# Global attention of a macaron block: 64-row score products and a weighted sum of four heads at once

**Trace summary.** How to read it: one execution, slowest core, us unless ns; L and a number is a source line. 1 busy time by engine, 2 the same in 40 slices (tenths; PEclk the granted TensorE clock), 3 DMA queues, 4 the chain that set the end, 5 groups by cost and what they waited for, 6 DMA issues and landing times.

```text
span 1548.8 us, 26573 instructions
## 1 busy us (share of the span) xinstructions
PE 1395.5 (90%) x9466; PEld 762.8 (49%) x9466; DVE 1222.2 (79%) x2406; ACT 1004.6 (65%) x2375; POOL 546.5 (35%) x417
## 2 busy tenths in 40 slices
PE   4999899999954789999999999999969999999988
PEld 2777656777623423322333322222336766676665
DVE  7999878999769778776567776655379998799985
ACT  2889839998336334555555555555649997499982
POOL 5777537776245000000000000000057775467761
PEclk9999999999978799999999999999979999999999
DMA  6000000000000000000000100000000000000000
GB/s 198 2 1 2 2 1 1 2 1 1 1 4 1 1 1 1 1 0 1 1 1 0 55 1 0 1 0 1 1 1 2 1 1 1 1 2 1 1 2 28
DMA packets 11721, 12.64 MB, mean 8 GB/s; under 512 B 2941, under 2 KB 10791, under 8 KB 11335
## 3 DMA queue, kind: packets, MB, share of 16 engines
q1 hardware_dynamic: 11527, 10.82, 2.1%
q0 software_dynamic: 64, 0.13, 0.1%
HBM read 9.90 MB, written 1.05 MB: 7 GB/s over the span
## 4 chain that ended last, share of the span: by engine, by line
PE 54%; DVE 24%; issue 10%; ACT 2%; POOL 1%; DVEq 0%; POOLq 0%; ACTq 0%
PE banks L1423 17%; PE banks L1382 9%; PE banks L1407 8%; PE banks L1128 7%; DVE arena L809 5%; DVE arena L815 4%; PE banks L1252 2%; PE banks L1255 2%; PE banks L1124 2%; DVE arena L857 2%; DVE arena L796 2%; PE banks L1264 2%; DVE arena L800 2%; DVE arena L1061 1%; PE banks L1410 1%
## 5 line engine op out<-in xcount | busy, mean ns | idle before, releaser
L1061 DVE TENSOR_REDUCE arena<-banks 128x1 f32<-128x512 f32 (+3 forms) x640 | 369.6, 608 | 178.4 <-PE banks L1382 105.5
L742 ACT ACTIVATE arena<-banks 128x1024 f32<-128x1024 f32 (+3 forms) x320 | 285.9, 896 | 258.9 <-PE banks L1407 162.4
L1423 PE MATMUL banks<-arena 128*16 128x512 f32 (+3 forms) x1280 | 292.0, 535 | 4.6 <-issue 3.4
L415 POOL TENSOR_TENSOR rstd<-mv,nhalf 128x4 f32<-128x4 f32 x12 | 12.2, 1019 | 651.6 <-DVE mv L774 651.6
L1382 PE MATMUL banks<-arena 128*128 128x512 bf16 (+3 forms) x640 | 219.1, 357 | 11.1 <-DVE arena L1061 7.0
L452 POOL TENSOR_TENSOR arena<-arena,nhalf 128x16 f32<-128x16 f32 x64 | 187.3, 2926 | 5.3
L553 ACT ACTIVATE arena<-banks,arena 128x128 f32<-128x128 f32 x512 | 179.8, 377 | 12.4 <-DVE arena L827 11.3
L1407 PE MATMUL banks<-arena 128*128 128x512 bf16 (+3 forms) x640 | 179.3, 351 | 4.2 <-ACT arena L733 4.2
L1382 PEld LDWEIGHTS banks<-arena 128*128 128x128 bf16 x640 | 60.3, 98 | 229.9 <-DVE arena L1061 173.9
L445 POOL TENSOR_TENSOR arena<-arena 128x512 f32<-128x512 f32 x64 | 81.7, 1277 | 191.4 <-DVE arena L800 191.4
L1128 PEld LDWEIGHTS banks<-arena 128*128 128x128 f32 x1024 | 138.8, 196 | 4.8
(11 more groups left out here) (171 smaller groups left out, 2537.1 us busy)
## 6 DMA issues: line engine op xcount, KB each, us to landing
arena<-c_rot SPq DMA_DIRECT2D x1, 2048.0 KB, 8.2
wqkv<-L_ffn_wqkv SPq DMA_DIRECT2D x2, 768.0 KB, 6.9
arena<-c_rot SPq DMA_DIRECT2D x1, 1536.0 KB, 8.6
xm<-L_attn_x SPq DMA_DIRECT2D x2, 512.0 KB, 4.8
out<-xm SPq DMA_DIRECT2D x4, 256.0 KB, 2.3
w<-L_ffn_w SPq DMA_DIRECT2D x2, 341.0 KB
arena<-c_rot SPq DMA_DIRECT2D x1, 512.0 KB, 5.8
xa<-m_factors SPq DMA_DIRECT2D x1, 512.0 KB, 8.0
```

What stands on the lines that cost most here:

```text
L742: sc.activation(pb[:, n % 4, :, 0:w], banks[:, psB[n % 2]:psB[n % 2] + 2, 0:w], ACT.Exp).then_inc(s_b_exp, 1)
L1061: ve.tensor_reduce(mpart[:, 4 * CH[ch][0] + h, k, c:c + 1], ring_bank[ev, n][:, 0:w], AX.X, ALU.max).then_inc(s_a_max, 1)
L1423: last = te.matmul(psum[BC][32 * h:32 * h + VW, lo:512], vv[:, j, 4 * g + h, :], pb[:, n % 4, h % 2, 0:512 - lo], start=j == 0, stop=j == ...
```

**Timings so far.**

- time, median of 3 (lowest to highest): 1550.93 us (1550.87 to 1551.33)
- span of the profiled execution: 1548.8 us
- PE busy, share: 1395.5 us, 90%
- DVE busy, share: 1222.2 us, 79%
- ACT busy, share: 1004.6 us, 65%
- POOL busy, share: 546.5 us, 35%
- L1382, scores for the maxima: 219.1 us, 640 instructions of 357 ns
- L1407, scores for the exponential: 179.3 us, 640 instructions of 351 ns
- the chain that ended last: PE 54%, DVE 24%, issue 10%
- of it L1423, L1382, L1407: 17%, 9%, 8%

**Task.**

```python
def _L0_attn_ref(x, W_DQ, W_UQ, W_DKV, W_UKV, W_QR, W_KR, W_O, q_norm_w, k_norm_w):
    ...
    scale = HD ** (-0.5)
    ...
    q = jnp.concatenate([q_c_norm, q_r], axis=-1)
    ...
    k = jnp.concatenate([k_c_norm, k_r], axis=-1)
    scores = jnp.einsum('bhqd,bhkd->bhqk', q, k) * scale
    causal = jnp.triu(jnp.full((t, t), -jnp.inf, dtype=scores.dtype), k=1)
    attn = jax.nn.softmax(scores + causal, axis=-1)
    ctx = jnp.einsum('bhqk,bhkd->bhqd', attn, v_c)
    out = jnp.einsum('bhtd,od->bhto', ctx, W_O)
    return out.transpose(0, 2, 1, 3).reshape(b, t, d)

x = L0_attn_x
x = x + 0.5 * _L0_ffn_ref(_layernorm(x, axis=-1), ...)
x = x + _L0_attn_ref(_layernorm(x, axis=-1), ...)
x = x + 0.5 * _L0_ffn_ref(_layernorm(x, axis=-1), ...)
```

**Patch.** The keys get the layout of the queries: `kst` holds two heads in 128 rows, without zeros. A and S multiply 64 rows only, rows 0 to 63 for an even head and 64 to 127 for an odd one. The order of the A events within a tile of queries is by key block and then by head, where it was by head and then by key block. A mask is added by two products of 64 rows, each with one half of an identity. V runs once for two S events, with all four heads of the group. GpSimd no longer fills the key stack with zeros, and VectorE copies each tile of keys by one instruction of 128 rows instead of two of 64. Some buffers of the arena move.

```diff
...
         shift = sb("shift", [P, 2, P])
 
 
-        masks = sb("masks", [P, 5, P], bf16)
-        wmask, cmask = masks[:, 0:3], masks[:, 3:5]
+        masks = sb("masks", [P, 9, P], bf16)
+        wmask, half_id = masks[:, 0:3], masks[:, 3:5]
+        cmask = masks[:, 5:9].rearrange("p (a s) k -> p a s k", a=2)
         nhalf = sb("nhalf", [P, 32])
         bd = sb("bd", [P, 4 * P])
         stat = sb("stat", [P, T, 6])
...
         frs = view([P, 2, G])
         ffn_words = at[0]
 
+        mask_in = gl.rearrange("p a b -> p (a b)")[:, 0:9 * P].rearrange("p (n c) -> p n c", n=9)
+
 
         spare = xa[1][:, 1:, :].rearrange("p t d -> p (t d)")
         bdw = spare[:, 0:8 * P].rearrange("p (n c) -> p n c", n=8)
         bdu = spare[:, 8 * P:9 * P]
         bdm = spare[:, 14 * P:15 * P]
-        mask_in = spare[:, 9 * P:14 * P].rearrange("p (n c) -> p n c", n=5)
         yT = spare[:, 0:2 * G * P].rearrange("p (n c) -> p n c", n=2)
         mst = spare.bitcast(bf16).rearrange("p (n t c r) -> p n t c r", n=4, t=G, c=2)
         at[0] = 0
-        kz = view([P, MH, NTOK], bf16)
+        SW = MH * HD
+
+        msq = view([P, G, 2 * SW])
+        nb = view([P, 2, G, SW])
+        kst = view([P, MH // 2, NTOK], bf16)
         qst = view([P, MH // 2, NTOK], bf16)
         vv = view([P, T, MH, VW])
         shared = at[0]
 
-        SW = MH * HD
         wqk = view([P, 2, SW])
-        msq = view([P, G, 2 * SW])
         mqkg = view([P, G, 3 * SW])
         mss = view([P, G * 2 * MH])
         msd = view([P, G * 2 * MH])
         mrn = view([P, G * 2 * MH])
         mnt = view([P, G * 2 * MH])
-        nb = view([P, 2, G, SW])
         stk = view([P, 2, G, MH, 8, HD], bf16)
 
         at[0] = shared
...
         a_list = []
         for n, (g, q) in enumerate(CH):
             for k in range(4 * q, 4 * q + 4):
-                for h in range(4):
-                    for c in range(q + 1):
+                for c in range(q + 1):
+                    for h in range(4):
                         a_list.append(("A", len(a_units)))
                         a_units.append((n, k, h, c))
             a_list.append(("P", n))
...
                         credit -= 1
                         emit(a_list.pop(0))
 
-                    while v_next < len(s_units) - (0 if (n, j, hp) == (len(CH) - 1, 4 * q + 3, 1) else V_LAG):
+                    while 2 * v_next + 2 <= len(s_units) - (0 if (n, j, hp) == (len(CH) - 1, 4 * q + 3, 1) else V_LAG):
                         emit(("V", v_next))
-                        ch, jj, hh = s_units[v_next]
-                        if (jj, hh) == (4 * CH[ch][1] + 3, 1):
+                        ch, jj, _ = s_units[2 * v_next]
+                        if jj == 4 * CH[ch][1] + 3:
                             v_last[ch] = v_next
                             sched.append(("E", ch))
                             due.append([C_LAG, ("C", ch)])
...
             pool.wait_ge(s_stk_zero, 1)
             nc.gpsimd.memset(stk[:, 1, :, :, MS, 0:3], 1.0).then_inc(s_stk_zero, 1)
             for g in range(NG):
-                nc.gpsimd.memset(kz[:, :, g * G * P:(g + 1) * G * P].bitcast(f32), 0.0).then_inc(s_kz_zero, 1)
                 if g == 0:
                     pool.wait_ge(s_wqk_scaled, 1)
                 pool.wait_ge(s_m_normed, g + 1)
...
                     w = 512 - max(0, P * (j - 4 * CH[ch][1]))
                     act.wait_ge(s_b_score, n + 1)
                     if n > 3:
-                        act.wait_ge(s_b_pv, n - 3)
+                        act.wait_ge(s_b_pv, (n - 4) // 2 + 1)
                     sc.activation(pb[:, n % 4, :, 0:w], banks[:, psB[n % 2]:psB[n % 2] + 2, 0:w], ACT.Exp).then_inc(s_b_exp, 1)
                 elif ev == "E":
                     act.wait_ge(s_b_pv, v_last[n] + 1)
...
                 ve.tensor_tensor(rest, rest, slots[:, :, 2, :], ALU.subtract).then_inc(s_m_part, 1)
 
             def k_stack_ev(g):
-                dve.wait_ge(s_kz_zero, g + 1)
                 for t in range(G):
                     k = G * g + t
                     dve.wait_ge(s_m_KT, k + 1)
                     src = psum[2 + t % 2].bitcast(bf16).rearrange("p (c t) -> p c t", c=MH // 2)
-                    kzv = kz[:, :, k * P:(k + 1) * P].rearrange("p (c a) t -> p a c t", a=2)
-                    ve.tensor_copy(kzv[0:64, 0], src[0:64])
-                    ve.tensor_copy(kzv[64:128, 1], src[64:128]).then_inc(s_m_kz, 1)
+                    ve.tensor_copy(kst[:, :, k * P:(k + 1) * P], src).then_inc(s_m_kst, 1)
 
             mean_square(0)
             normalise(0)
...
                 if ev == "A":
                     ch, k, h, c = a_units[n]
                     hd = 4 * CH[ch][0] + h
+                    r = head_rows(hd)
                     w = min(512, P * (k + 1) - 512 * c)
                     diag = c == k // 4
-                    ins = te.matmul(bank[:, 0:w], qst[:, hd // 2, k * P:(k + 1) * P], kz[:, hd, 512 * c:512 * c + w],
+                    ins = te.matmul(bank[:, 0:w], qst[r, hd // 2, k * P:(k + 1) * P], kst[r, hd // 2, 512 * c:512 * c + w],
                                     start=True, stop=not diag, skip_group_check=True)
                     if diag:
-                        ins = te.matmul(bank[:, w - P:w], identb[:], cmask[:, 0, :], start=False, stop=True, skip_group_check=True)
+                        for a in range(2):
+                            ins = te.matmul(bank[:, w - P:w], half_id[r, a, :], cmask[r, 0, a, :], start=False, stop=a == 1, skip_group_check=True)
                     ins.then_inc(s_a_score, 1)
                 elif ev == "M":
 
...
                         pe.wait_ge(s_m_mrow, ch + 1)
                     if n > 1:
                         pe.wait_ge(s_b_exp, n - 1)
+                    diag = j >= 4 * q
+                    pair = 2 * g + hp
                     for h2 in range(2):
-                        hd = 4 * g + 2 * hp + h2
-                        score = psum[psB[n % 2] + h2]
-                        diag = j >= 4 * q
-                        last = te.matmul(score[:, 0:512 - lo], kz[:, hd, j * P:(j + 1) * P], qst[:, hd // 2, 512 * q + lo:512 * (q + 1)],
+                        r = head_rows(h2)
+                        last = te.matmul(psum[psB[n % 2] + h2][:, 0:512 - lo], kst[r, pair, j * P:(j + 1) * P], qst[r, pair, 512 * q + lo:512 * (q + 1)],
                                          start=True, stop=not diag, skip_group_check=True)
-                        if diag:
-                            last = te.matmul(score[:, 0:P], identb[:], cmask[:, 1, :], start=False, stop=True, skip_group_check=True)
+                    if diag:
+                        for a in range(2):
+                            for h2 in range(2):
+                                r = head_rows(h2)
+                                last = te.matmul(psum[psB[n % 2] + h2][:, 0:P], half_id[r, a, :], cmask[r, 1, a, :],
+                                                 start=False, stop=a == 1, skip_group_check=True)
                     last.then_inc(s_b_score, 1)
                 elif ev == "V":
-                    ch, j, hp = s_units[n]
+                    ch, j, _ = s_units[2 * n]
                     g, q = CH[ch]
                     lo = max(0, P * (j - 4 * q))
-                    pe.wait_ge(s_b_exp, n + 1)
+                    pe.wait_ge(s_b_exp, 2 * n + 2)
                     if j == 0:
                         if ch > 0:
                             pe.wait_ge(s_c_ev, ch)
                         pe.wait_ge(s_c_zero, 1)
                         pe.wait_ge(s_v_one, 1)
-                    for h in (2 * hp, 2 * hp + 1):
+                    for h in range(4):
                         last = te.matmul(psum[BC][32 * h:32 * h + VW, lo:512], vv[:, j, 4 * g + h, :],
-                                         pb[:, n % 4, h % 2, 0:512 - lo],
+                                         pb[:, 2 * (n % 2) + h // 2, h % 2, 0:512 - lo],
                                          start=j == 0, stop=j == 4 * q + 3, skip_group_check=True)
                     last.then_inc(s_b_pv, 1)
                 elif ev == "C":
...
     BIG = np.float32(-1e30)
     a = np.arange(P)
     by_query, by_key = a[None, :] <= a[:, None], a[:, None] <= a[None, :]
-    c["c_masks"] = np.stack([np.where(m, np.float32(0), BIG) for m in (even, odd, first, by_query, by_key)], 1)
+    window = [np.where(m, np.float32(0), BIG) for m in (even, odd, first)]
+
+    halves = [np.tile(m[64 * s:64 * s + 64], (2, 1))
+              for m in (np.eye(P, dtype=np.float32), np.where(by_query, np.float32(0), BIG), np.where(by_key, np.float32(0), BIG)) for s in range(2)]
+    c["c_masks"] = np.stack(window + halves, 1)
     c["c_bdmask"] = (a[:, None] // 8 == a[None, :] // 8).astype(np.float32)
     half = np.arange(0, DH, 2, dtype=np.float32)
     inv = (1.0 / np.float32(10000.0) ** (half / np.float32(DH))).astype(np.float32)
```

(11 more changed lines are left out.)

**Effect.** New time over old: 0.9051, so faster.

The changed kernel takes 1404.06 us (median of 4, 1401.52 to 1405.74) against 1550.9 us before: a ratio of 0.9051, 95% interval 0.9038 to 0.9064, or 147 us less. The profiled execution spans 1403.2 us.

What follows compares the result with a forecast made beforehand. TensorE was taken to set the pace from about 515 to 1110 us, with VectorE and ScalarE limiting the gain. 1551 less 145 for the attention stage and 5 in front made about 1401; forecast 1403 us, range 1370 to 1442.

Steps and rivals of the forecast that it cites:

- The weighted sum: Global attention on TensorE: four heads side by side take about as long as two, 1.04 us, halving the line: 146 us less.
- the gap before each step: TensorE's gap in front of each weighted-sum step: forecast as only a small part of the 146 us.
- The scores: The step's two heads, 0.59 us in turn, overlap on 64-row halves: up to 0.2 us in 320 steps, some 55 us.
- The masks: Mask products on TensorE: about 512 more of roughly 0.05 us each, a cost of 25 us, partly overlapped.
- The limit: Attention schedule: TensorE alone would end 160 to 180 us earlier; VectorE's maxima and ScalarE's exponentials leave 145 us.
- The step of four heads: In the attention schedule, a pair of two-head steps, 3.8 us, can fall to some 2.5 us.
- The stages in front: Before the attention: one 0.69 us key copy replaces two for each of 16 tiles, no zero fill: 5 us less.
- The way to slower: Neither four column groups nor two row halves overlap further, extra masks fully paid: near 1571 us; chance of slower 0.03.
- the give-back: The part of TensorE's 160 to 180 us not arriving because of VectorE and ScalarE: 15 to 35 us.

**Why the time came out as forecast, and where the parts differed.**

The kernel became 147 us faster, 1550.9 to 1404.06 us, and 1403 had been forecast. The main cause is that TensorE, busy almost without a break through the global attention, now runs products side by side in the array: with the weighted sum of four heads alone the kernel gained 117 us, with the 64-row scores alone 78. Part of what the two could give together was lost again to VectorE's maxima.

**The weighted sum: right in size.** The prediction read from the page that two heads already overlap (685 us of instructions in 292 us of busy time) and said that four would take no longer, 146 us less. The line went to 152.5 us, 140 less, with 1.05 us for four heads. With only the weighted sum changed the kernel took 1434.56 us, 117 us less. The prediction called the gap before each step a small part. By the trace before, TensorE loses about 0.1 us before and after each weighted sum, and 160 steps fewer make some 32 us of it, an estimate.

**The scores: right in kind, too small.** The prediction set 55 us for the two heads of a step overlapping, less up to 25 for the masks, so 30 to 55 us. It set nothing for a product of the A scores (for the maxima) beside one of the S scores (for the exponential) on the other row half. With the weighted sum put back to two heads the changed kernel took 1472.95 us, 78 us less than before the change, about 7 of them from the key copies and the zero fill: 71 us for the rows, masks paid. When that kernel took all products on rows 0 to 63, at the same number and size, it took 1600.01 us, 127 us more, of which a lower granted clock makes some 30. So the gain is the overlap. A product of half the rows is not shorter: on one row half the next one starts 0.22 us after one of 512 columns, as before the change.

**The masks: wrong in sign.** The prediction took the 512 more mask products as a pure cost, 25 us, partly overlapped. In the changed kernel the two mask lines are busy for 65.8 and 51.3 us where they had 57.0 and 51.2, about 9 us more. And with whole 128-row masks, 512 products fewer, it took 1453.82 us, 50 us more. Splitting the masks keeps the row size the same from product to product; each change of it left about 0.11 us without a new product. That kernel also had a lower granted clock. By its four executions some 36 of the 50 us remain at the changed kernel's clock, an estimate. Only where nothing ran beside them, with all products on one row half, do the 512 products seem to cost what was said: that kernel's 1600.01 us, less 29 to 36 for its lower clock, stand 20 to 27 us above the 1544 that the copies alone would give. That too is an estimate.

**The limit: right in kind, too small.** The prediction took 145 us for the attention's schedule out of 160 to 180, because VectorE and ScalarE would come into the way. The schedule gave 140. The two parts alone sum to 195 us, and 48 of them did not arrive together. With the maxima over half the columns the changed kernel took 1353.46 us, 51 us less: VectorE, busy for 93 of 100 us from 550 us on, is now the limit there. That all 48 us are VectorE's is not shown. By the granted shares over the schedule the clock cost 10 us before, 12 with the weighted sum alone, 17 with the scores alone and 26 in the changed kernel, so up to 7 of the 48 are the clock's, an estimate. ScalarE was not tried. The step of four heads was forecast at 2.5 us and is 2.6 in the median, 2.9 on average. The exponential of 1.02 to 1.04 us in this sum stands in the trace before, not in the rows that the prediction names, which give the mean of all widths, 896 ns.

**The stages in front: right.** One key copy of 0.69 us instead of two, and no zero fill, let the schedule start 6.8 us earlier; 5 had been said. Whether the copies or the zero fill gave it was not run.

**The way to slower: did not come, but its price is real.** It was that nothing overlaps further and the masks are paid, 1571 us. Four column groups and two row halves did overlap. The kernel with one row half and the weighted sum of two heads, which is that case, took 1600.01 us. By the granted shares 29 to 36 us of it are a lower clock, which leaves 1564 to 1571.

That the total was met within 1 us is luck. The scores with their masks gave 71 us where 30 to 55 were set down, and the give-back was 48 us where 15 to 35 were; the two errors nearly cancel.

**What to carry to other kernels.**

Where TensorE is the limit, compare count times mean with the busy time of a line, and put products that use half the rows or a quarter of the columns next to each other on different parts of the array; also across lines. A line's own busy time does not show that, the engine's total does: with the 64-row scores alone the five lines of the attention gave up 38.5 us one by one, and TensorE 81.5. Keep the shape, rows and weight columns, the same from product to product, masks included, even if that doubles their number, and group those that need another one, as the four heads of the weighted sum are here. And ask what the next engine has left: two parts worth 117 and 78 us gave 147, with VectorE's maxima at 93% of the dense stretch.

**What was unexpected in the hardware.**

A change between 64-row and 128-row products leaves about 0.11 us without a new product. Together with a lower clock this cost 50 us in a kernel with 512 products fewer than the changed one. The kernel before has such gaps too, between the scores with weights of 128 columns and the weighted sum with weights of 16: it starts 0.31 us after a score product of 512 columns, where another score product starts after 0.22. Going from bf16 to f32 with 128 columns of weights left no such gap (0.06 us after a product of 128 columns).

The granted clock differs between kernels of nearly the same work. Full speed, 1.00, is 2.4 GHz, and the other level is 1.2 GHz; a granted share between 0.5 and 1 is a stretch with both. Where the schedule begins, after a stage in which TensorE was busy for 6.4 of 18 us at a granted clock of 0.60 (482 to 500 us of the changed kernel), it was 0.68 in the changed kernel (508 to 550 us), 0.51 with whole masks and 0.55 with one row half (508 to 560 us). In the latter it was 0.96 over the 540 us after that, although TensorE was busy for 534.9 of them; in the kernel before it was 1.00 at the same load. No run here tells why.
